# Layer border: the down-projection in two parts around the next queries, mixer tiles and the turning of the later rows moved into the next layer's first step

## The chip, the cores and the metric

The kernel runs on the 8 cores of one Trainium2 chip. Each core computes two of the sixteen sequences on its own; weights are repeated on every core and nothing is exchanged. The time is the device time of the slowest core, in microseconds (us). In each core TensorE (PE, with its weight loads PEld) does the matmuls and transposes, VectorE (DVE), ScalarE (ACT) and GpSimd (POOL) the rest, and SyncE (SP) issues most of the transfers. Each engine works through its own list of instructions in order; semaphores make one wait for another.

## What is computed

The program has a first block (a chunked attention with memory, gated by a mixture of experts) and a second block, in which the change lies. The second block takes `xn`, a layernorm of x, and computes two things from it, cut here to their core:

```python
s = _L1_attn_ref(xn, ...)     # the mixer: 16 heads of 64, causal, softmax over the queries, then z @ W_o.T + b_o
g = _silu(_L1_ffn_ref(xn, ...))
x = x + s * g

# _L1_ffn_ref: two layers, one after the other
for l in range(2):
    h = shift_token(x)        # the upper 64 channels come from the row before
    q, k, v = split(h @ wqkv) # 8 heads of 64
    q, k = rotary(l2norm(q) * qs, l2norm(k) * ksc)
    x = x + local_attention(q, k, v) @ wo      # window of 64, looks one window back
    h = layernorm(shift_token(x)) * lg + lb
    a, g = split(h @ w1 + b1)
    x = x + (a * gelu(g)) @ w2 + b2
```

The mixer doesn't depend on the two layers, and its work is spread between theirs.

## The kernel before, in words

A core's rows are two sequences of 512, so 8 tiles of 128 rows: tiles 0 to 3 are sequence 0, tiles 4 to 7 (the "later" rows, `LATER` = 1) are sequence 1. The residual of the two-layer part is `xc`. PSUM has 8 banks of 512 float32 columns, all named `bank`; the local attention uses 0 to 3, the mixer 4 to 7. The order of the work is written out by hand, engine by engine, and there is no planner.

**A layer's attention** (`attentions`, steps `i`, one for each tile). In step i PE does the local scores of tile i, the queries and keys of tile i + 2 (`queries_keys`, helper `project_local`, L720), the values of tile i + 2, turns weights and heads, and so on. One head pair p of the mixer runs in each step beside it: `f_scores` in three units (L1303 and the mask at L1306), the maxima on DVE (L1575), the exponentials on ACT (L1453), the values (`f_values_in`, L1287), and `project_pair` (L712) for the next pair. In layer 1 the pairs are 8 to 15, the steps start at i = 0 with pair 8, and the queries of tiles 0 and 1 are done ahead, in the border.

**The border between the layers** (`between_layers`). The feed-forward of sequence 0 ends, its result is added to `xc` (`fed_forward`, L1740), and those rows are transposed ("turned", `shifted_turning`, L1758) so that the next layer's queries can start, while the feed-forward of sequence 1 still runs. That one consists of three parts f of an up-projection (`up_part`, L1692, twice 3 matmuls of 512 columns), a gelu on ACT for each (L1719), a product on DVE for each (L1734, releases `u_ready`), and the down-projection (`down`, L1700, 4 matmuls for each f, which show as 8 records in the trace). Between these PE does the queries, keys and values of tiles 0 and 1 of the next layer, and the mixer's output projection of sequence 0 (`mixer_output`, L1063, four tiles n of 8 matmuls, 16 records each), which DVE takes with the bias (`take_mixer`, L1072). Here `z` are the semaphores of the layer that ends and `y` those of the next ("second_..." in the lists of instructions).

**The chain of one tile's queries.** ACT copies and squares the two banks (`take_qk`, L730 and L733); DVE sums the squares (L753, L754), turns half a rotation (L745) and multiplies by the cosines (L760), all in `cosines`; POOL turns the other half (L745) and takes the power -1/2 (L113), both in `rotate`; DVE adds (`rotated`, L1223) and scales (`unit`, L1230, releases `qk_ready`); PE turns the heads (`turn_heads`, L1189), ACT takes them (`take_turned`, L1198 to L1204), and then the scores can run (L1316, L1320). `take_qk` of tile t waits until DVE and POOL have used tile t - 1, since there is one buffer.

**The turning of rows.** `hH` and `hL` are the high and low parts of the turned and shifted rows, which every projection reads. ACT writes `hH` from PSUM (`shifted_high`, L195 and L196), DVE subtracts it to get `hL` (`shifted_low`, L105). For the later rows this stands in the border, though the first tile that reads them is tile 4, in step 2.

**The weights of the next layer** are split in two parts as well: ACT makes the high part (L1669), POOL the low part (`next_low`, L105, `w12L`).

## Time and profile before

| | us |
|---|---|
| median of 3 runs | 598.95 (598.52 to 628.84) |
| the profiled execution, its own time | 598.51 |
| its span on the slowest core, core 1 | 596.7 |
| spans of the eight cores | 592.2 to 596.7 |

| engine, core 1 | busy us | share of the span | instructions |
|---|---|---|---|
| PE | 526.2 | 88% | 4784 |
| PEld | 420.5 | 70% | 4784 |
| DVE | 474.0 | 79% | 875 |
| ACT | 353.0 | 59% | 838 |
| POOL | 233.3 | 39% | 159 |

The span is the time from the first to the last instruction on the core. The first block and the start of the second take up to about 240 us, layer 0 of the second block runs to about 390 us, the border to about 424 us, and layer 1 fills the rest. A row of a timeline has its start and its length in us; the square brackets tell how long the engine had been idle before it, and for whom. Matmuls overlap, so lengths add up to more than the time; in the chain of waits each piece has only the time until the next. The granted clock of TensorE is 1.00 at 2.4 GHz and 0.50 at 1.2 GHz, and a value between them is a mean over the stretch.

### The profile page before, as it was taken

The page shows a single profiled execution, that of the slowest core. Times are in us where ns is not written, and L with a number is a line of the kernel's source. Part 1 is how long each engine was busy: PE and PEld are TensorE (multiplying, and loading weights), DVE is VectorE, ACT ScalarE, POOL GpSimd, SP SyncE. Part 2 cuts the span into 40 slices and gives each one's busy share as a digit, 9 for nine tenths or more (in the row PEclk, how much of TensorE's full clock was granted, in tenths as well). Part 3 has the DMA queues.
Part 4 walks back from the last instruction along what each step waited for, and adds up shares of the span by engine and source line. Part 5 has one row for each costly group of instructions (what it writes and reads, how often), then busy time and mean ns, then how long its engine had stood idle before and what let it go on. Part 6 is the DMA issues. An engine that isn't in the chain of part 4 may idle for free.

```text
span 596.7 us, 12389 instructions; the slowest of 8 cores (592.2 to 596.7 us)
## 1 busy us (share of the span) xinstructions
PE 526.2 (88%) x4784; PEld 420.5 (70%) x4784; DVE 474.0 (79%) x875; ACT 353.0 (59%) x838; POOL 233.3 (39%) x159
## 2 busy tenths in 40 slices
PE   7859999999828979589999989888889999989894
PEld 6749999999725668356766666667656777666684
DVE  4899999999979787978888876566888888866243
ACT  3717876766532454467767766653667678756423
POOL 2404384342208443555454430414355555501111
PEclk8878999999965895979999999998999999989899
DMA  7494100000002000100000002000000000000001
GB/s 208 107 314 123 64 2 21 1 1 2 2 2 87 3 1 0 28 20 19 20 19 12 9 20 80 2 1 9 19 20 20 20 19 19 20 1 1 1 1 35
DMA packets 13387, 20.16 MB, mean 34 GB/s; under 512 B 3081, under 2 KB 8594, under 8 KB 13330
## 3 DMA queue, kind: packets, MB, share of 16 engines
q1 hardware_dynamic: 13330, 19.38, 11.5%
q8 instruction: 38, 0.62, 0.4%
q14 instruction: 19, 0.16, 0.1%
HBM read 13.81 MB, written 0.52 MB: 24 GB/s over the span
## 4 chain that ended last, share of the span: by engine, by line
PE 42%; DVE 12%; ACT 9%; issue 6%; POOL 1%; POOLq 0%; ACTq 0%; DVEq 0%
PE bank L1303 6%; PE bank L1045 5%; PE bank L720 4%; ACT early L1453 4%; PE bank L1063 2%; PE bank L1692 2%; PE bank L1700 2%; PE bank L1333 2%; PE bank L1287 2%; PE bank L1375 2%; PE bank L1306 2%; DVE nmax L1575 2%; PE bank L1352 2%; PE bank L712 1%; PE bank L869 1%
## 5 line engine op out<-in xcount | busy, mean ns | idle before, releaser
L1453 ACT ACTIVATE early<-bank,nmax 128x512 f32<-128x512 f32 (+3 forms) x128 | 66.1, 525 | 82.3 <-PE bank L1045 43.8
L745 POOL TENSOR_TENSOR work<-work,sint 128x512 f32<-128x512 f32 x28 | 36.4, 1318 | 94.0 <-ACT work L730 91.6
L608 PE MATMUL bank<-w,turned 128*128 128x128 f32 x576 | 71.9, 279 | 0.0
L1575 DVE TENSOR_REDUCE nmax<-bank 128x2 f32<-128x1024 f32 (+1 forms) x64 | 51.2, 821 | 24.9 <-PE bank L1306 24.5
L461 ACT ACTIVATE turned<-bank,b 128x256 f32<-128x256 f32 x144 | 56.5, 477 | 22.9 <-PE bank L595 22.9
L608 PEld LDWEIGHTS bank<-w,turned 128*128 128x128 f32 x576 | 68.9, 195 | 1.1 <-ACT turned L461 0.8
L113 POOL TENSOR_TENSOR nrm<-nrm,minus_half 128x16 f32<-128x16 f32 x16 | 58.8, 3675 | 3.7 <-DVE nrm L754 2.4
L554 POOL TENSOR_TENSOR acc<-acc,ys 128x256 f32<-128x256 f32 x32 | 26.4, 824 | 56.7 <-ACT ys L471 56.4
L1537 POOL TENSOR_TENSOR early<-v,rsum 128x512 f32<-128x512 f32 x16 | 27.2, 1700 | 54.0 <-DVE rsum L1582 54.0
L595 PE MATMUL bank<-xH,w1H 128*128 128x256 f32 x144 | 44.0, 306 | 0.6 <-POOL w1L L105 0.6
L1045 PE MATMUL bank<-early 128*64 128x512 f32 (+3 forms) x256 | 41.5, 445 | 0.2 <-DVE kL L106 0.2
L595 PE MATMUL bank<-xL,w1H 128*128 128x256 f32 x144 | 40.9, 284 | 0.0
L595 PE MATMUL bank<-xH,w1L 128*128 128x256 f32 x144 | 40.9, 284 | 0.0
L1303 PE MATMUL bank<-qH,kH 64*128 64x512 f32 (+3 forms) x128 | 27.0, 419 | 14.1 <-ACT early L1453 10.4
L409 DVE TENSOR_TENSOR turned<-turned,s 128x256 f32<-128x256 f32 x64 | 37.7, 629 | 0.0
L406 DVE TENSOR_TENSOR s<-mu,kc 128x256 f32<-128x256 f32 x64 | 35.6, 597 | 0.0
L1303 PEld LDWEIGHTS bank<-qH,kH 64*128 64x128 f32 x128 | 12.2, 187 | 30.2 <-ACT early L1453 19.9
L595 PEld LDWEIGHTS bank<-xH,w1H 128*128 128x128 f32 x144 | 27.8, 193 | 1.1 <-ACT late L445 1.0
L471 ACT ACTIVATE ys<-bank,cw 128x128 f32<-128x128 f32 x72 | 22.6, 367 | 9.4 <-PE bank L608 9.0
L595 PEld LDWEIGHTS bank<-xH,w1L 128*128 128x128 f32 x144 | 27.8, 193 | 0.0
L595 PEld LDWEIGHTS bank<-xL,w1H 128*128 128x128 f32 x144 | 27.6, 192 | 0.0
L400 DVE TENSOR_TENSOR s<-turned,kac 128x256 f32<-128x256 f32 x64 | 27.2, 465 | 0.0
(275 smaller groups left out, 1495.6 us busy)
## 6 DMA issues: line engine op xcount, KB each, us to landing
v2s<-v SPq DMA_DIRECT2D x30, 130.0 KB, 2.3
w_raw<-in_w SPq DMA_DIRECT2D x3, 768.0 KB, 6.8
w<-in_w SPq DMA_DIRECT2D x3, 768.0 KB, 7.2
early<-early SPq DMA_DIRECT2D x8, 128.0 KB, 2.8
wqkv_raw<-in_wqkv SPq DMA_DIRECT2D x1, 768.0 KB, 5.2
turned<-in_wqkv SPq DMA_DIRECT2D x1, 768.0 KB, 5.5
x<-in_x SPq DMA_DIRECT2D x2, 256.0 KB, 3.8
woT<-in_woT SPq DMA_DIRECT2D x1, 512.0 KB, 8.0
```

The source lines that it names most:

```text
L113: return e.tensor_tensor(a, a, exponent, ALU.pow)
L400: ins = e.tensor_tensor(W3, M3, of_halves("kac", h, t).unsqueeze(2).broadcast_to(shape), ALU.mult)
L406: ins = e.tensor_tensor(W3, u.unsqueeze(3).broadcast_to(shape), of_halves("kc", h, t).unsqueeze(2).broadcast_to(shape), ALU.mult)
L409: ins = e.tensor_tensor(M, M, W, ALU.add)
L461: e.activation(m["hact"][:, i % 2, f, :], m["bank"][:, 2 * (i % 2) + f // 2, (f % 2) * GC:(f % 2 + 1) * GC], ACT.Silu, bias=m["b1"][:, x * ...
L595: ins = e.matmul(m["bank"][:, 2 * (i % 2) + f // 2, (f % 2) * GC:(f % 2 + 1) * GC], w[:, x, f * P:(f + 1) * P], group(t, g), start=(j == 0 ...
L608: ins = e.matmul(m["bank"][:, 4 + i % 2, n * P:(n + 1) * P], m["hact"][:, i % 2, f, n * P:(n + 1) * P], m["w2"][:, x, f, :], start=(f == 0 ...
L745: return e.tensor_tensor(o[:, :, :, a:a + half], r[:, :, :, half - a:2 * half - a], m["sint"][:, l, :, t % NT, a:a + half].unsqueeze(2).br ...
L1045: ins = e.matmul(m["bank"][h * DH1:(h + 1) * DH1, KEY_BANK, k * P:T], m["vs1"][:, k, h * DH1:(h + 1) * DH1], m["p1"][:, h, KOFF[k]:KOFF[k] ...
L1303: e.matmul(m["bank"][:, FS + h, AT[k]:AT[k] + KLEN[k]], kk[rows, k * P:(k + 1) * P], qq[rows, k * P:T], start=(i == 0), stop=True, skip_gr ...
L1453: ins = e.activation(m["p1"][:, h, KOFF[k]:KOFF[k] + KLEN[k]], m["bank"][:, FS + h, AT[k]:AT[k] + KLEN[k]], ACT.Exp, bias=m["nmax"][:, p % ...
L1575: ins = e.tensor_reduce(m["nmax"][:, p % 2, k, :], m["bank"][:, FS:FS + 2, AT[k]:AT[k] + KLEN[k]], AX.X, ALU.max, negate=True)
```

## The change

- On PE in the border the second up-projection part of the later rows comes ahead of the queries of tile 0. The down-projection is cut: parts 0 and 1, then the queries and keys of tile 1, then part 2. Mixer tile 0 follows, then the values of tile 1, the turning of heads of tile 0, and mixer tile 1.
- Mixer tiles 2 and 3 move into step 0 of layer 1, between the queries of tile 2 and the second unit of `f_scores`. Their taking on DVE moves to behind the second maxima of step 0.
- The turning of the later rows moves from the border to the end of step 0. ACT now copies the turned rows into a staging tile in SBUF (the later half of `s1`, free at that time), and from there into `hH`; POOL and no longer DVE makes `hL`, from the staging tile.
- ACT and DVE follow in their orders: gelu 1 and product 1 come ahead of the taking and the cosines of tile 0.
- The waits follow: queries of tile 3 wait until ACT has emptied the bank of the turned rows (`hT_high`), the first scores of the mixer no longer wait for `hT_low`, and PE leaves the border only when the later rows are added (`ff_ready`).

PE's list in the border, from the last matmul of the values of tile 0 on, before. L1700 with `w22` is the down-projection, L1063 with `woT1` a mixer tile, and L720 the queries:

```order
L720 MATMUL bank<-wqkv2H,hL 128x512
L1700 MATMUL bank<-w22,work 128x128 [waits u_ready]
L1700 MATMUL bank<-w22,work 128x128 x3
L1700 MATMUL bank<-w22,work 128x128 [waits u_ready]
L1700 MATMUL bank<-w22,work 128x128 x3
L1700 MATMUL bank<-w22,work 128x128 [waits u_ready]
L1700 MATMUL bank<-w22,work 128x128 x3
L1063 MATMUL bank<-woT1,late 128x128 [waits f_z_ready]
L1063 MATMUL bank<-woT1,late 128x128 x7
L720 MATMUL bank<-wqkv2H,hH 128x512 [waits second_raw_ready,second_square_ready,second_v_ready,second_hT_low]
```

The same place of the changed kernel, right behind the values of tile 0; L1729 is now the down-projection:

```order
L1729 MATMUL bank<-w22,work 128x128 [waits u_ready]
L1729 MATMUL bank<-w22,work 128x128 x3
L1729 MATMUL bank<-w22,work 128x128 [waits u_ready]
L1729 MATMUL bank<-w22,work 128x128 x3
L720 MATMUL bank<-wqkv2H,hH 128x512 [waits second_raw_ready,second_square_ready,second_v_ready,second_hT_low]
L720 MATMUL bank<-wqkv2L,hH 128x512
L720 MATMUL bank<-wqkv2H,hL 128x512
L720 MATMUL bank<-wqkv2H,hH 128x512
L720 MATMUL bank<-wqkv2L,hH 128x512
L720 MATMUL bank<-wqkv2H,hL 128x512
L1729 MATMUL bank<-w22,work 128x128 [waits u_ready]
L1729 MATMUL bank<-w22,work 128x128 x3
```

The queries of tile 1 now stand ahead of the last part of the down-projection, and the mixer tile behind it.

PE's list in step 0 of layer 1, from the end of the queries of tile 2 to the second unit of the mixer's scores (384 columns), before:

```order
L720 MATMUL bank<-wqkv2L,hH 128x512
L720 MATMUL bank<-wqkv2H,hL 128x512
L1303 MATMUL bank<-qH,kH 128x384 [waits f_p_ready]
L1303 MATMUL bank<-qH,kH 128x384
L1303 MATMUL bank<-qL,kH 128x384 x2
```

And in the changed kernel, where L1068 is the mixer's output and L1315 the scores:

```order
L720 MATMUL bank<-wqkv2L,hH 128x512
L720 MATMUL bank<-wqkv2H,hL 128x512
L1068 MATMUL bank<-woT1,late 128x128 [waits f_z_ready]
L1068 MATMUL bank<-woT1,late 128x128 x15
L1315 MATMUL bank<-qH,kH 128x384 [waits f_p_ready]
L1315 MATMUL bank<-qH,kH 128x384
L1315 MATMUL bank<-qL,kH 128x384 x2
```

Two mixer tiles, 16 matmuls, now stand ahead of the second unit.

DVE's list in the border of the changed kernel, from products 0 and 1 (L1764) to the adding of the later rows (L1770); of before it differs in that product 1 stood beside product 2, behind the cosines (L760):

```order
L1764 SCALAR_TENSOR_TENSOR work<-bank,b,work 128x512 [waits up_done,gelu_ready] x2
L753 TENSOR_REDUCE nrm<-work 128x16 [waits second_square_ready]
L754 TENSOR_SCALAR nrm<-nrm 128x16 [waits ff_chain]
L745 TENSOR_TENSOR work<-work,sint 128x16x32 [waits second_raw_ready]
L760 TENSOR_TENSOR work<-work,cost 128x1024 [waits ff_chain]
L1764 SCALAR_TENSOR_TENSOR work<-bank,b,work 128x512 [waits up_done,gelu_ready]
L1237 TENSOR_TENSOR work<-work 128x1024 [waits kbd_ready,tables_ready]
L1244 TENSOR_TENSOR work<-work,nrm 128x1024 [waits y_added,y_scaled]
L1770 TENSOR_TENSOR xc<-xc,bank 128x512 [waits bias_added,down_done]
```

Product 2 alone is left behind the cosines; `rotated` (L1237) and `unit` (L1244) still follow it.

The diff, without the hunk headers' context that doesn't matter:

```diff
--- before.py
+++ after.py
@@ -764,6 +764,11 @@
+def staged(m, s):
+    return rows_of(m, "s1", s).rearrange("p n d -> p (n d)")
 def chunk_attention(nc, block, m, f, z):
     GROUPS = ((0, NT, 6), (NT, TT - 1, 0), (TT - 1, TT, 4))
@@ -1155,8 +1160,17 @@
     e.wait_ge(z["square_ready"], 2 * (t + 1))
+def shifted_turning(e, m, z, s, bank):
+    for n in range(NT):
+        ins = e.transpose(m["bank"][:, bank, n * P:(n + 1) * P], m["xc"][:, s * NT + n, :], m["ident"][:])
+    ins.then_inc(z["xT_in_psum"], 1)
 def queries_keys(e, m, z, l, t):
-    if l:
+    if l and t == 3:
+        e.wait_ge(z["hT_high"], 2)
+    elif l:
         e.wait_ge(z["hT_low"], t // NT + 1)
     if t >= 1:
         e.wait_ge(z["v_ready"], t)
@@ -1291,8 +1305,6 @@
         def f_scores(p, u):
             if u == 0:
                 e.wait_ge(f["f_qk_low"], 2 * p + 2)
-            if u == 0 and l and p == NHP * l:
-                e.wait_ge(z["hT_low"], NB)
             if p or u:
                 e.wait_ge(f["f_p_ready"], NU * p + u)
@@ -1386,6 +1398,8 @@
                     pair_values(e, m, f, p - 1, FIRST_KEYS)
             if i + 2 < TT and (l or i + 2):
                 queries_keys(e, m, z, l, i + 2)
+            if i == 0 and l:
+                mixer_output(e, m, f, l - 1, range(2, NT))
             if i == TT - 1:
                 e.wait_ge(z["x_ready"], NT)
@@ -1424,6 +1438,9 @@
                 if i == TT - 1:
                     e.wait_ge(z["h_ready"], 1)
                 project_pair(e, m, f, p + 1)
+            if i == 0 and l:
+                wait_taken(e, z, 2)
+                shifted_turning(e, m, z, LATER, B + 1)
             if 0 <= i - 2 < TT:
                 output(i - 2)
             if i == TT:
@@ -1523,6 +1540,13 @@
                 f_high(p + 1)
             if p is not None and 0 <= i < TT - 1:
                 exps(i)
+            if i == 0 and l:
+                half, stage = D // 2, staged(m, LATER)
+                e.wait_ge(z["xT_in_psum"], 2)
+                e.activation(stage[0:half], m["bank"][0:half, B + 1, :], ACT.Copy)
+                e.activation(stage[half:D, 1:T], m["bank"][half:D, B + 1, 0:T - 1], ACT.Copy).then_inc(z["hT_high"], 1)
+                e.wait_ge(z["hT_high"], 2)
+                e.activation(m["hH"][:, LATER, :], stage, ACT.Copy).then_inc(z["hT_high"], 1)
         take_pair(e, m, f, LAST_PAIR)
         load_table(e, m, ACT.Gelu)
@@ -1553,6 +1577,9 @@
                 rsqrt(e, m, m["r1"][:, 0:NT]).then_inc(z["rstd_ready"], 1)
             if i in pair_of:
                 f_scale(pair_of[i])
+            if i == 0 and l:
+                e.wait_ge(z["hT_high"], 3)
+                split(e, m["hH"][:, LATER, :], m["hL"][:, LATER, :], staged(m, LATER)).then_inc(z["hT_low"], 1)
             if i == TT and l + 1 < DEPTH:
                 next_low(e, m, z, 0)
         e.wait_ge(z["h_ready"], 1)
@@ -1626,6 +1653,8 @@
                 soften(i)
             if p is not None:
                 f_maxima(p, 1)
+            if i == 0 and l:
+                take_mixer(e, m, f, l - 1)
             if i == TT - 1:
                 e.wait_ge(z["h_ready"], 1)
@@ -1693,13 +1722,14 @@
         ins.then_inc(z["up_done"], 1)
-def down(e, m, z, l, s):
-    for f in range(NFB):
+def down(e, m, z, l, s, parts=range(NFB)):
+    for f in parts:
         e.wait_ge(z["u_ready"], NFB * s + max(f, 1) + 1)
         for n in range(NT):
             ins = e.matmul(m["bank"][:, 4 * s, n * P:(n + 1) * P], m["rows"][s][2][:, f, n * P:(n + 1) * P], m["w22"][:, l, f, :],
                            start=(f == 0 and n == 0), stop=(f == NFB - 1), skip_group_check=True)
-    ins.then_inc(z["down_done"], 1)
+    if parts[-1] == NFB - 1:
+        ins.then_inc(z["down_done"], 1)
 def first_feed_forward(e, m, z, l):
@@ -1751,38 +1781,29 @@
     normed_rows(e, m, LATER).then_inc(z["hn_ready"], 1)
-def shifted_turning(e, m, z, y, s, bank):
-    e.wait_ge(z["ff_ready"], s + 1)
-    for n in range(NT):
-        ins = e.transpose(m["bank"][:, bank, n * P:(n + 1) * P], m["xc"][:, s * NT + n, :], m["ident"][:])
-    ins.then_inc(y["xT_in_psum"], 1)
 def between_layers(nc, block, m, f, z, y, l):
-    TURNED_ROWS = (LOCAL_TURN_BANK, 4 * LATER + 1)
     @block.tensor
     def _(e):
         first_feed_forward(e, m, z, l)
-        shifted_turning(e, m, z, y, 0, TURNED_ROWS[0])
+        e.wait_ge(z["ff_ready"], 1)
+        shifted_turning(e, m, y, 0, LOCAL_TURN_BANK)
         e.wait_ge(z["hnT_low"], LATER + 1)
         e.wait_ge(f["f_z_ready"], NHP * (l + 1))
         up_part(e, m, z, LATER, 0)
+        up_part(e, m, z, LATER, 1)
         e.wait_ge(z["next_low"], 1)
         queries_keys(e, m, y, l + 1, 0)
-        up_part(e, m, z, LATER, 1)
         up_part(e, m, z, LATER, 2)
         values(e, m, y, 0)
-        down(e, m, z, l, LATER)
+        down(e, m, z, l, LATER, range(0, 2))
+        queries_keys(e, m, y, l + 1, 1)
+        down(e, m, z, l, LATER, range(2, NFB))
         mixer_output(e, m, f, l, range(0, 1))
-        queries_keys(e, m, y, l + 1, 1)
-        shifted_turning(e, m, z, y, LATER, TURNED_ROWS[1])
-        mixer_output(e, m, f, l, range(1, 2))
         values(e, m, y, 1)
         turn_heads(e, m, y, 0)
-        mixer_output(e, m, f, l, range(2, NT))
+        mixer_output(e, m, f, l, range(1, 2))
+        e.wait_ge(z["ff_ready"], NB)
     @block.scalar
     def _(e):
@@ -1792,10 +1813,10 @@
         e.wait_ge(z["hnT_in_psum"], LATER + 1)
         scaled_rows(e, m, l, LATER, 4 * LATER + 1).then_inc(z["hnT_ready"], 1)
         e.wait_ge(y["xT_in_psum"], 1)
-        shifted_high(e, m, 0, TURNED_ROWS[0]).then_inc(y["hT_high"], 1)
+        shifted_high(e, m, 0, LOCAL_TURN_BANK).then_inc(y["hT_high"], 1)
         gelu_part(e, m, z, l, LATER, 0)
+        gelu_part(e, m, z, l, LATER, 1)
         take_qk(e, m, y, 0)
-        gelu_part(e, m, z, l, LATER, 1)
         gelu_part(e, m, z, l, LATER, 2)
         e.wait_ge(y["proj_done"], 3)
         take_values(e, m, y, 0)
@@ -1803,8 +1824,6 @@
         next_high(e, m, z, 1)
         take_qk(e, m, y, 1)
         load_table(e, m, ACT.Exp)
-        e.wait_ge(y["xT_in_psum"], 2)
-        shifted_high(e, m, LATER, TURNED_ROWS[1]).then_inc(y["hT_high"], 1)
         e.wait_ge(y["proj_done"], 6)
         take_values(e, m, y, 1)
         e.wait_ge(z["next_low"], 2)
@@ -1824,28 +1843,24 @@
     def _(e):
         link = chained(e, z["ff_chain"])
-        def shifted(s):
-            e.wait_ge(y["hT_high"], s + 1)
-            for part in ("hH", "hL"):
-                e.memset(m[part][D // 2:D, s, 0:1].bitcast(F32), 0.0)
-            shifted_low(e, m, s, TURNED_ROWS[s]).then_inc(y["hT_low"], 1)
         later_norms(e, m, z, link, l)
         fed_forward(e, m, z, 0)
         row_parts(e, m, z, LATER)
-        shifted(0)
+        e.wait_ge(y["hT_high"], 1)
+        for part in ("hH", "hL"):
+            e.memset(m[part][D // 2:D, 0, 0:1].bitcast(F32), 0.0)
+        e.memset(staged(m, LATER)[D // 2:D, 0:1], 0.0)
+        shifted_low(e, m, 0, LOCAL_TURN_BANK).then_inc(y["hT_low"], 1)
         product(e, m, z, l, LATER, 0)
+        product(e, m, z, l, LATER, 1)
         cosines(e, m, y, link, l + 1, 0)
-        product(e, m, z, l, LATER, 1)
         product(e, m, z, l, LATER, 2)
         rotated(e, m, y, 0)
         unit(e, m, y, 0)
         fed_forward(e, m, z, LATER)
         cosines(e, m, y, link, l + 1, 1)
-        shifted(LATER)
         rotated(e, m, y, 1)
         unit(e, m, y, 1)
-        take_mixer(e, m, f, l)
     @block.sync
     def _(e):
```

## Rows read from the trace of the kernel before

**Rows 1.** view of all cores: span and mean granted clock of each.

```profile
core 1: 596.7 us, clock 0.935
```

**Rows 2.** the chain that ended last, core 1: start, length in us, what.

```profile
395.44 2.69 PE bank L1700 x24
...
405.53 1.23 DVE nrm L753
...
408.73 0.76 DVE work L1734
...
415.89 1.39 PE bank L720 x6
...
...
420.20 0.87 PE bank L1189 x8
421.08 3.57 PE bank L1063 x32
...
427.26 1.24 DVE nmax L1575
```

**Rows 3.** timeline of PE, core 1: start, length, what, count, idle before.

```profile
402.47 0.47 PE L720 MATMUL bank<-wqkv2H,hH 128*128 128x512 f32 x1 [0.19 <-DVE hL L105]
...
409.53 4.57 PE L1700 MATMUL bank<-w,work 128*128 128x128 f32 x24 [2.04 <-DVE work L1734]
...
417.12 0.60 PE L1758 MATMUL bank<-ident,xc 128*128 128x128 f32 x4
...
424.49 0.59 PE L1316 MATMUL bank<-local,identb 128*128 128x512 bf16 x2
...
430.10 0.45 PE L1303 MATMUL bank<-qH,kH 64*128 64x384 f32 x2 [1.43 <-ACT early L1453]
...
439.30 0.61 PE L1316 MATMUL bank<-local,identb 128*128 128x512 bf16 x2
...
441.32 0.50 PE L1303 MATMUL bank<-qH,kH 64*128 64x512 f32 x2 [0.38 <-DVE kL L106]
```

**Rows 4.** windows, core 1: stretch, busy us of each engine, granted clock, DMA share, GB/s.

```profile
410.00:412.00 2.00, 2.00 (x12) 2.00 (x11) 1.97 (x3) 0.00 (x0) 2.00 (x2) 0.50 0.00 0
```

**Rows 5.** timeline of PE, core 2: the same places.

```profile
410.70 2.94 PE L1700 MATMUL bank<-w,work 128*128 128x128 f32 x24 [2.04 <-DVE work L1734]
...
424.03 0.59 PE L1316 MATMUL bank<-local,identb 128*128 128x512 bf16 x2
...
440.82 0.61 PE L1316 MATMUL bank<-local,identb 128*128 128x512 bf16 x2
```

**Rows 6.** timeline of DVE, core 1.

```profile
410.05 1.22 DVE L1223 TENSOR_TENSOR work<-work 128x1024 f32<-128x1024 f32 x1
411.30 2.72 DVE L1230 TENSOR_TENSOR work<-work,nrm 128x1024 f32<-128x1024 f32 x1
...
426.08 0.69 DVE L1072 TENSOR_TENSOR s<-bank,bo 128x512 f32<-128x512 f32 x1
...
433.29 0.83 DVE L754 TENSOR_SCALAR nrm<-nrm 128x16 f32<-128x16 f32 x1
```

**Rows 7.** timeline of POOL, core 1.

```profile
407.04 3.29 POOL L113 TENSOR_TENSOR nrm<-nrm,minus_half 128x16 f32<-128x16 f32 x1 [0.67 <-DVE nrm L754]
410.30 2.64 POOL L105 TENSOR_TENSOR w12L<-turned,w12H 128x768 fp32r<-128x768 f32 x1
...
431.59 2.50 POOL L745 TENSOR_TENSOR work<-work,sint 128x512 f32<-128x512 f32 x2 [8.09 <-ACT work L730]
...
447.19 2.51 POOL L745 TENSOR_TENSOR work<-work,sint 128x512 f32<-128x512 f32 x2 [6.96 <-ACT work L730]
```

**Rows 8.** timeline of ACT, core 1.

```profile
420.11 0.58 ACT L195 ACTIVATE hH<-bank 64x512 fp32r<-64x512 f32 x1
...
444.20 0.69 ACT L1453 ACTIVATE early<-bank,nmax 128x512 f32<-128x512 f32 x1 [2.86 <-PE bank L1045]
```

**Rows 9.** all instructions on tile w12L: duration in ns min/median/max, first and last start.

```profile
L105 POOL TENSOR_TENSOR w12L<-w_raw,w12H x1: 1812/1812/1812, 216.7 to 216.7; 128x768 fp32r<-128x768 f32 x1
```

## The prediction

> **What bounds the kernel now.** I read the view of all cores first: the slowest is core 1 with 596.7 us [rows 1], and its profiled execution took 598.51 us, 0.44 below the median of 598.95. The sum is made against 598.51. Then I read the chain that ended last, only where the diff lies. It goes from DVE's sum of squares of tile 0 at 405.53 to the product at 408.73, and stays with PE from the down-projection on until the mixer's two last tiles end at 424.65 [rows 2]. The reader should see that the border is a row of PE work with one hole, and that the hole's end is a product that stood behind the cosines of tile 0.
>
> The timeline of PE gives the hole: 2.04 us idle ahead of the down-projection at 409.53. It then took 4.57 us for its 24 records [rows 3]; the same 24 took 2.69 in the chain for sequence 0 [rows 2]. The windows view says why: the granted clock was 0.50 from 410 to 412, which is 1.2 GHz, after PE had been idle [rows 4]. So the hole costs 2.04 + (4.57 - 2.69) = 3.92 us on core 1. On core 2, with the same hole, the down-projection took 2.94 and hardly lost clock [rows 5]. In step 0 of layer 1 the second unit of scores comes after 1.43 us of idle PE, waiting for exponentials [rows 3].
>
> **The border on PE, part by part.** No matmul is added or removed, so I count what becomes of the gaps.
>
> Up part 1 now comes ahead of the queries of tile 0. Before, these waited for `hL` until 402.47, with 0.19 of idle time [rows 3]; with the tail of the last matmul, some 0.16, PE could have started the next at 402.1. An up part is six matmuls of 512 columns like the six of the queries, 1.39 us [rows 2]. So up part 1 fills the wait (0.35 gained) and the queries start at 402.1 + 1.4 = 403.5, 1.0 later. Everything that hangs on them moves by 1.0: the sum of squares from 405.53 to 406.5, the end of the cosines from 408.73 to 409.75. Of the products, 1 is done before all this and only product 2 (0.76 [rows 2]) still stands behind: its end is 410.45.
>
> PE's values of tile 0 ended at 407.3 before (409.53 - 2.04, less such a tail), and now at 407.0. Down parts 0 and 1 have their products and follow at once, 16 records at 2.69 / 24 = 0.112, 1.8 us, to 408.8. The queries of tile 1 follow, 1.4, to 410.2. Down part 2 waits for product 2: a gap of 0.35. It runs to 411.4, mixer tile 0 (half of 3.57 [rows 2]) to 413.2, the values of tile 1 (half of the queries, 0.7) to 413.9.
>
> Turning the heads of tile 0 needs `unit` on DVE. `rotated` starts behind product 2 at 410.45 and takes 1.22 [rows 6]. `unit` took 2.72 here, and POOL's split `w12L` beside it 2.64 [rows 6, 7], whereas the same split took 1.81 where nothing met it [rows 9], and `rotated`, an instruction of the same size as `unit`, 1.22. I read that as the one waiting for the other: the split waits for `rotated`, then `unit` for the split, 1.5 too long. It repeats: POOL's power ends at 407.04 + 1.0 + 3.29 = 411.3 [rows 7], the split waits until 411.7, ends at 413.5, and `unit` at 414.75. So PE waits 0.9 for the turning, which takes 0.87 [rows 2]; mixer tile 1 ends at 417.4.
>
> The Trainium skill (SBUF — State Buffer, Who interferes with whom) has the rule for this: a DVE instruction with two SBUF inputs and a GpSimd instruction that reads SBUF exclude each other for a whole instruction. The trace agrees, with 2.72 against 1.22. It speaks against the new split of `hL` on POOL: by the rule that one could hold up a `unit` by its whole length.
>
> The taking of tile 0's heads by ACT is three copies, each 0.58 at most by L195 [rows 8], so 1.7 in all; it runs beside mixer tile 1 (1.8) and is covered, and without the tile it would stand on the path. The local scores of tile 0 start at 417.5, against 424.49 [rows 3]: 7.0 earlier.
>
> **Step 0.** PE came to the end of the queries of tile 2 at 430.10 - 1.43 = 428.7 [rows 3], 428.4 without the last matmul's tail. From the local scores to there it is 3.9 us as before: 421.4. The mixer tiles 2 and 3 take 3.57, to 425.0, and the second unit of scores follows. Before it started at 430.10 [rows 3]: 5.1 earlier.
>
> Does the exponential chain allow it? DVE: adding the later rows (0.7) from 414.75, the cosines of tile 1 (3.3, by 405.53 to 408.73), `rotated` 1.25, then `unit`, which waits for POOL's power (sum of squares at 416.9 plus 3.3), so it ends at 421.5. The first maxima start there, 5.75 before their 427.26 [rows 2]. From them to a possible second unit it was 430.10 - 427.26 = 2.84, so 424.35. PE's 425.0 is later, with 0.65 to spare.
>
> By gaps the same sum: gone are 2.04, 1.88, 0.35, 1.43 and the turning of the later rows, which is now later (4 transposes, 0.43 by the start of the next matmul [rows 3]); new are 0.35 and 0.9. That gives 6.13 - 1.25 = 4.9, near enough to 5.1. I take 4.9.
>
> What comes later in step 0:
> - The taking of the mixer on DVE, 0.69 [rows 6], now stands between the second maxima and the cosines of tile 2, on the chain to the third maxima. Against it, DVE's small L754 took 0.83 there [rows 6], beside POOL's two L745 from 431.59 [rows 7]. These move by 5.75, DVE only by 4.9 less 0.65, so they end ahead of L754, which falls back to some 0.17. Between 0 and 0.65 is lost; I take 0.3.
> - The turning of the later rows comes ahead of the local scores of tile 1 at 439.30, 0.43 late. The scores of pair 9 behind it were waiting 0.38 for DVE [rows 3]; 0.1 is left.
> - ACT: three copies of the size of L195, 0.58 each [rows 8], 1.7 in all. They fit into ACT's 2.86 us of idle time ahead of 444.20 [rows 8], which hides them; what exceeded it would delay all the exponentials of step 1.
> - POOL's new split of 512 columns (1.2 to 1.8, by L745 at 1.25 a piece [rows 7] and `w12L`) starts when ACT's copies end, at 444.20 - 2.86 + 1.7 = 443.0 in the old times. POOL was idle for 6.96 ahead of 447.19 [rows 7], and DVE then does maxima from PSUM, so nothing waits for it. Its first reader is in step 2. DVE is rid of the same work in the border.
>
> **The sum:** 4.9 - 0.3 - 0.1 = 4.5 us. 598.51 - 4.5 = 594.0.
>
> **The rivals.**
> - *The clock falls elsewhere.* The new gaps are 0.9 and, in step 0, the wait for the third unit that stays. Core 2 took 440.82 - 424.03 = 16.8 us for step 0 [rows 5], core 1 439.30 - 424.49 = 14.8 [rows 3]: a fall there costs 2.0. It would leave 2.5, 596.0. For it: core 2 fell there, with holes of 1.4. Against it: one of step 0's holes is filled.
> - *The shared path of DVE and POOL costs more.* After `w12L` POOL has L745 of tile 1 ready, whose input now comes early. If that goes first too, `unit` ends 1.3 later, the turning with it: 595.3, and the hole of 2.2 us ahead of the turning is as long as the one removed.
> - *More is gained.* Cores that lost the clock in step 0, such as core 2, gain those 2.0 as well, and if the slowest core is spared a fall later on, the time is 592.0.
> - *Slower: the mixer tiles in step 0 cost more than the border gives.* They put 3.57 into a hole of 1.43. This decides as soon as the local scores of tile 0 start less than 2.2 us earlier, after 422.3. If the turning of heads stays where it was (420.2 [rows 2]), held by `unit`, they start at 422.8: the second unit is at 430.3, 0.2 late, and with 0.65 for the taking the time is 599.4. Against it: `unit` would have to slip by over 5 us.
>
> **How the numbers follow.** The forecast has 0.50 (592.3 to 595.5: without the 0.3, or with all of it and a longer wait for `unit`), the fallen clock 0.20, the shared path 0.10, more gained 0.12, slower 0.08. The predicted time is 594.0. The range runs from 591.6, just below the larger gain, to 597.6, a fallen clock and a longer `unit` together; the slower case lies outside. Over 2% is 12 us, about what a measurement of this kernel can tell from no change, and none of the cases comes near it: faster 0.01, same 0.97, slower 0.02.
>
> **What would show it.** PE without a hole ahead of the down-projection, and its 24 records at 2.4 GHz; a wait of about 0.35 ahead of its last 8, and of 0.9 ahead of the turning of heads; `unit` of tile 0 again near 2.7; no idle time ahead of the second unit of scores; from the turning of sequence 0's rows to the local scores of tile 1 about 36 us. The prediction is wrong if the clock falls in the border nevertheless, if the first maxima wait more than 0.65 longer than reckoned, or if ACT's copies delay step 1.

## The result, and the profile after

The changed kernel took 591.90 us (median of 4 runs, 590.19 to 593.10) against 598.74 of the kernel before: ratio 0.9886, 95% interval 0.9854 to 0.9917, so 5 to 9 us less. That is 1.1%, clear of the noise and below the 2% that the prediction counts as faster. The forecast was 594.0, its range 591.6 to 597.6. The profiled execution took 593.1 us, 5.4 less than that of the kernel before.

In later comparisons most executions of every kernel had one die at a mean clock near 0.91 and were some 9 us longer, so the experiments are read from the mean span of the cores at a clock over 0.925: 594.4 us for the kernel before (142 such cores) and 588.5 for the changed one (74) in one comparison, a gain of 5.9 with a standard error of 0.3. The ratio of the times in that comparison, 0.995 with an interval from 0.9874 to 1.0027, could not tell the gain from none.

The view of all cores, answering to [rows 1]:

```profile
core 1: 587.6 us, clock 0.941
...
core 5: 591.3 us, clock 0.942
```

The slowest core is now core 5. Core 1, on which the forecast was made, went from 596.7 to 587.6. The cores of one execution differ by 9 us, mostly ahead of the change (the turning of sequence 0's rows starts between 393.0 and 400.2 us), so I measure the change over a stretch that holds it and little else: from that turning to the local scores of tile 2. On core 1 it was 56.0 us before and is 50.6 now, 5.4 less. Over the eight cores the mean went from 56.6 to 50.8, 5.8 less.

Of core 1's 9.1 us of span the other 3.7 lie outside: 0.8 ahead of the turning, and 2.9 behind the scores of tile 2. There it had run at 1.2 GHz twice (granted clock 0.50 from 530 to 532 us and from 554 to 556), and in the same places the clock is 1.00 now. On a mean of the cores the two parts outside give 0.2 and 0.4.

The parts of the stretch, on core 1 in us from the turning (398.90 before, 398.14 now):

| | before | after | earlier by | forecast |
|---|---|---|---|---|
| scores of tile 0 | 25.59 | 18.14 | 7.45 | 7.0 |
| second unit of the mixer's scores | 31.20 | 25.82 | 5.38 | 4.9 to 5.1 |
| scores of tile 1 | 40.40 | 35.41 | 4.99 | 4.4 |
| scores of the next pair | 42.42 | 36.97 | 5.45 | 4.5 |

(The third forecast is the prediction's 36 us from the turning.) The timeline of PE, core 1 of the changed kernel, answering to [rows 3]:

```profile
406.10 1.95 PE L1729 MATMUL bank<-w,work 128*128 128x128 f32 x16
407.81 0.48 PE L720 MATMUL bank<-wqkv2H,hH 128*128 128x512 f32 x1
...
409.68 1.16 PE L1729 MATMUL bank<-w,work 128*128 128x128 f32 x8 [0.25 <-DVE work L1764]
410.67 1.95 PE L1068 MATMUL bank<-woT,late 128*128 128x128 f32 x16
...
413.56 1.09 PE L1203 MATMUL bank<-ident,work 128*128 128x128 f32 x8 [0.24 <-DVE work L1244]
414.49 1.95 PE L1068 MATMUL bank<-woT,late 128*128 128x128 f32 x16
416.28 0.59 PE L1328 MATMUL bank<-local,identb 128*128 128x512 bf16 x2
...
420.30 3.73 PE L1068 MATMUL bank<-woT,late 128*128 128x128 f32 x32
423.96 0.44 PE L1315 MATMUL bank<-qH,kH 64*128 64x384 f32 x2
...
427.28 0.39 PE L1315 MATMUL bank<-qH,kH 64*128 64x256 f32 x2 [1.57 <-ACT early L1470]
...
433.11 0.60 PE L1166 MATMUL bank<-ident,xc 128*128 128x128 f32 x4
433.55 0.59 PE L1328 MATMUL bank<-local,identb 128*128 128x512 bf16 x2
...
435.11 0.50 PE L1315 MATMUL bank<-qH,kH 64*128 64x512 f32 x2
```

The hole of 2.04 us ahead of the down-projection has become two waits of 0.25 and 0.24. The 16 records of parts 0 and 1 follow the values without idle time and give way to the queries after 1.71 us. The second unit (384 columns) starts right behind the mixer tiles, where 1.43 us were idle. One large hole is left, 1.57 ahead of the third unit.

The windows of the same core, where [rows 4] had 0.50:

```profile
410.00:412.00 2.00, 2.00 (x20) 2.00 (x19) 1.97 (x2) 1.98 (x4) 2.00 (x2) 1.00 0.00 0
```

DVE of core 1, answering to [rows 6] (L1244 is `unit`, L1602 the maxima, L1077 the taking of the mixer):

```profile
409.54 1.21 DVE L1237 TENSOR_TENSOR work<-work 128x1024 f32<-128x1024 f32 x1
410.79 2.72 DVE L1244 TENSOR_TENSOR work<-work,nrm 128x1024 f32<-128x1024 f32 x1
...
420.04 1.22 DVE L1602 TENSOR_REDUCE nmax<-bank 128x2 f32<-128x1024 f32 x1
...
425.00 0.96 DVE L1602 TENSOR_REDUCE nmax<-bank 128x2 f32<-128x768 f32 x1 [1.35 <-PE bank L1318]
425.87 0.68 DVE L1077 TENSOR_TENSOR s<-bank,bo 128x512 f32<-128x512 f32 x1
...
427.72 0.17 DVE L754 TENSOR_SCALAR nrm<-nrm 128x16 f32<-128x16 f32 x1
```

POOL of core 1, answering to [rows 7]:

```profile
410.45 1.98 POOL L105 TENSOR_TENSOR w12L<-turned,w12H 128x768 fp32r<-128x768 f32 x1
...
424.36 2.49 POOL L745 TENSOR_TENSOR work<-work,sint 128x512 f32<-128x512 f32 x2 [5.57 <-ACT work L730]
...
436.90 1.27 POOL L105 TENSOR_TENSOR hL<-s,hH 128x512 fp32r<-128x512 f32 x1 [2.90 <-ACT hH L1549]
440.98 2.53 POOL L745 TENSOR_TENSOR work<-work,sint 128x512 f32<-128x512 f32 x2 [2.81 <-ACT work L730]
```

And ACT, answering to [rows 8], behind its three new copies:

```profile
436.20 0.63 ACT L1549 ACTIVATE hH<-s 128x512 fp32r<-128x512 f32 x1
437.99 0.69 ACT L1470 ACTIVATE early<-bank,nmax 128x512 f32<-128x512 f32 x1 [1.17 <-PE bank L1050]
```

`unit` again takes 2.72, beside a split of 1.98. L754 takes 0.17 where it took 0.83, for POOL's two L745 now end before it. ACT is still idle for 1.17 after its copies, so these delay nothing, and POOL's new split lies between two idle stretches.

### The profile page after: what moved, and what is told of

It reads as the page before. It is cut to its first block, busy times and chain, and to the rows that moved or that the text cites. A ratio compares the mean times of both kernels' runs of the same rounds, so it can differ in the third digit from the quotient of the medians.

```text
span 591.3 us, 12390 instructions; the slowest of 8 cores (582.5 to 591.3 us)
## 1 busy us (share of the span) xinstructions
PE 523.9 (89%) x4784; PEld 419.2 (71%) x4784; DVE 475.0 (80%) x872; ACT 353.6 (60%) x839; POOL 235.5 (40%) x160
## 4 chain that ended last, share of the span: by engine, by line
PE 41%; DVE 14%; ACT 8%; issue 6%; POOL 0%; ACTq 0%; POOLq 0%; DVEq 0%
PE bank L1315 6%; PE bank L1050 5%; ACT early L1470 4%; PE bank L720 3%; PE bank L1721 3%; PE bank L1301 2%; PE bank L1068 2%; PE bank L1318 2%; PE bank L1387 2%; PE bank L712 2%; PE bank L1345 2%; DVE nmax L1602 2%; PE bank L1364 2%; PE bank L1332 2%; PE bank L1203 1%
## 5 line engine op out<-in xcount | busy, mean ns | idle before, releaser
L608 PEld LDWEIGHTS bank<-w,turned 128*128 128x128 f32 x576 | 70.1, 198 | 3.6 <-issue 2.7
L1602 DVE TENSOR_REDUCE nmax<-bank 128x2 f32<-128x1024 f32 (+1 forms) x64 | 51.2, 821 | 24.1 <-PE bank L1318 23.7
L745 POOL TENSOR_TENSOR work<-work,sint 128x512 f32<-128x512 f32 x28 | 37.2, 1347 | 83.5 <-ACT work L730 81.3
L461 ACT ACTIVATE turned<-bank,b 128x256 f32<-128x256 f32 x144 | 56.6, 481 | 22.4 <-PE bank L595 22.4
L1561 POOL TENSOR_TENSOR early<-v,rsum 128x512 f32<-128x512 f32 x16 | 27.2, 1700 | 51.8 <-DVE rsum L1609 51.8
L1315 PE MATMUL bank<-qH,kH 64*128 64x512 f32 (+3 forms) x128 | 26.8, 415 | 10.5 <-ACT early L1470 8.2
L400 DVE TENSOR_TENSOR s<-turned,kac 128x256 f32<-128x256 f32 x64 | 32.7, 549 | 0.0
L406 DVE TENSOR_TENSOR s<-mu,kc 128x256 f32<-128x256 f32 x64 | 32.3, 546 | 0.0
L1315 PEld LDWEIGHTS bank<-qH,kH 64*128 64x128 f32 x128 | 12.0, 184 | 25.9 <-ACT early L1470 17.3
```

The costliest lines, as they stand in the source:

```text
L400: ins = e.tensor_tensor(W3, M3, of_halves("kac", h, t).unsqueeze(2).broadcast_to(shape), ALU.mult)
L406: ins = e.tensor_tensor(W3, u.unsqueeze(3).broadcast_to(shape), of_halves("kc", h, t).unsqueeze(2).broadcast_to(shape), ALU.mult)
L461: e.activation(m["hact"][:, i % 2, f, :], m["bank"][:, 2 * (i % 2) + f // 2, (f % 2) * GC:(f % 2 + 1) * GC], ACT.Silu, bias=m["b1"][:, x * ...
L608: ins = e.matmul(m["bank"][:, 4 + i % 2, n * P:(n + 1) * P], m["hact"][:, i % 2, f, n * P:(n + 1) * P], m["w2"][:, x, f, :], start=(f == 0 ...
L745: return e.tensor_tensor(o[:, :, :, a:a + half], r[:, :, :, half - a:2 * half - a], m["sint"][:, l, :, t % NT, a:a + half].unsqueeze(2).br ...
L1315: e.matmul(m["bank"][:, FS + h, AT[k]:AT[k] + KLEN[k]], kk[rows, k * P:(k + 1) * P], qq[rows, k * P:T], start=(i == 0), stop=True, skip_gr ...
```

## The experiments

Spans are the means over the cores read, against the kernel before in the same comparison; "local" is the stretch from the turning to the scores of tile 2, the mean of eight cores (56.6 before); "unit 2" is the second unit on core 1.

| kernel | cores read | span against before | local | unit 2 |
|---|---|---|---|---|
| changed kernel, again | 74 | -5.9 | 51.0 | 25.9 |
| one, mixer in the border | 24 | -3.6 | 53.8 | 27.4 |
| two, turning in the border | 46 | -4.5 | 53.6 | 27.7 |
| three, only the mixer moved | 32 | +0.7 | 58.4 | 33.6 |
| four, hole filled | 29 | -1.7 | 56.3 | 29.6 |
| five, three holes filled | 44 | -2.3 | 54.5 | 29.6 |
| six, down-projection whole | 62 | -4.4 | 52.6 | 26.8 |
| seven, up part behind | 32 | -3.2 | 53.8 | 29.2 |
| eight, split behind `unit` | 78 | -6.4 | 50.9 | 25.5 |
| nine, eight with a filled hole | 28 | -7.5 | 50.4 | 25.5 |
| ten, third mixer tile later | 40 | -6.0 | 50.8 | 24.8 |
| eleven, eight and ten together | 52 | -5.9 | 51.5 | 25.5 |

The standard error of a span is 0.2 to 0.5, that of a difference 0.3 to 0.5. The stretch and "unit 2" come from one profiled execution of each kernel. The changed kernel stands in one comparison, with runs five, eight and ten; one to four, and six, seven, nine and eleven, are two others, so their spans are set beside its -5.9 across comparisons. Spans and local stretches go together, though most spans gain somewhat more (up to 1.5). The ratios of times that were given (six 0.9845, eight 0.9941, nine 0.9894, eleven 0.9993) have intervals 1.2 to 3.3 points wide and don't rank the kernels.

**The changed kernel, again**, as the measure for the runs beside it.

> The changed kernel as it is, to stand beside the experiments of the same call. In its own measurement it was 0.9886 of the kernel before; the same is expected. Its way from the turning of sequence 0's rows to the local scores of tile 2 was 50.6 us on six of eight cores, against 56.0 to 57.7 before.

Its second units repeat the first profile to 0.06 us on every core. The stretch of about 50.6 us was, in the first profile, that of five cores and not six; two had 50.9 and one 51.5, here three have 51.5 to 51.8.

**One: the mixer tiles stay in the border.** In `between_layers` of the changed kernel:

```diff
-        mixer_output(e, m, f, l, range(1, 2))
+        mixer_output(e, m, f, l, range(1, NT))
```

with the taking back at the border's end.

> The changed kernel with mixer tiles 2 and 3 and their taking back in the border; the cut down-projection and the late turning stay. My theory: the tiles belong into step 0 because they fill the hole of 1.43 us ahead of the second unit of scores. Back in the border they move the local scores of tile 0 by 3.6 us, the first maxima then wait for PE, the hole of 1.4 comes back and with it, on some cores, a fall of the clock in step 0 worth 2.0. From 591.9 that gives 593.3 to 595.3, and from the turning of sequence 0's rows to the local scores of tile 1 about 37 us instead of 35.4. Rival: the tiles are PE work wherever they stand, and the order of the border alone gives the gain: 591.9, and 35.4.

PE, core 1:

```profile
428.27 0.44 PE L1315 MATMUL bank<-qH,kH 64*128 64x384 f32 x2 [1.43 <-ACT early L1468]
```

The hole of 1.43 us is back, the second unit comes 1.5 later, the span is 2.3 longer than the changed kernel's (differences to before: -3.6 and -5.9). The stretch is 2.8 longer, about twice the hole, since the clock falls behind it on seven of eight cores: from the second unit to the scores of tile 1 core 1 took 11.1 us, and core 7, which kept the clock, 9.6 as in the changed kernel. I had expected about 37 us to the scores of tile 1; it was 38.4 on core 1.

**Two: the turning of the later rows stays in the border**, with its copies on ACT and its subtraction on DVE ahead of `rotated`.

> The changed kernel with the turning of the later rows back in the border (PE at its very end, ACT's two copies behind the taking of the heads, DVE's two subtractions ahead of the rotation of tile 1); the rest stays. My theory: PE pays 0.44 us in the border and saves as much in step 0, DVE pays 1.5 us of which most falls on time it has; 592 to 593. Rival: DVE is what sets the first maxima of step 0, so that its 1.5 us come in full and the late turning gave that share of the gain: 593.4 and more, with the second unit of scores 1 us or more later than in the changed kernel.

DVE and PE, core 1:

```profile
417.95 0.06 DVE L1853 MEMSET hH<- 64x1 f32 x1 [0.87 <-ACT hH L196]
...
418.04 1.39 DVE L105 TENSOR_TENSOR hL<-bank,hH 64x512 fp32r<-64x512 f32 x2
```

```profile
419.52 0.50 PE L1315 MATMUL bank<-qH,kH 64*128 64x512 f32 x2 [1.40 <-issue]
```

The second unit comes 1.9 later, as the rival said, but not by the rival's way. The turned rows lie in bank 5, which is one of the mixer's, so the run also has the old wait of the mixer's first scores for `hT_low` back. DVE's subtraction ends at 419.43, and PE, idle for 1.40, starts these scores at 419.52. With the 0.43 of the turning that makes the 1.9. From there on PE has no idle time up to the second unit at 425.63. The first maxima, at 421.97, would have allowed it at 424.8 (2.84 later, as the prediction reckons), so they don't set it. The larger part of what moving the turning gives is thus this wait of PE for DVE, not the maxima. Behind it the clock fell on five of eight cores (0.50 from 430 to 432 on core 1), at 1.5 us each.

**Three: only the mixer tiles are moved**, in the kernel before.

> The kernel before with one edit: mixer tiles 2 and 3 and their taking move into step 0. My theory: the hole of 1.43 in step 0 is filled, the one in the border and its slow clock stay. DVE's rotation and scaling of tile 1 then set the first maxima, 1.2 us earlier than before, and the clock no longer falls in step 0 (2.0 on five of eight cores): 597.5 by the first alone, 595.5 with the second. Rival, the slower one of my prediction: 3.6 us of matmuls go ahead of the second unit while the border isn't shorter by more than it was, 599 or more.

PE, core 1:

```profile
418.00 1.95 PE L1063 MATMUL bank<-woT,late 128*128 128x128 f32 x16
...
423.66 0.76 PE L1316 MATMUL bank<-local,identb 128*128 128x512 bf16 x2 [2.14 <-ACT turned L1204]
424.35 1.98 PE L1320 MATMUL bank<-turned 64*64 64x128 f32 x32
```

This is the slower rival with its mechanism: the scores of tile 0 come 1.3 earlier, less than the 2.2 from which it decides, and the second unit 2.4 later. The two mixer tiles had covered the taking of heads; without them PE idles 2.14 us there, and the 32 small matmuls behind took 1.98 against 1.10 in the changed kernel. The span is 0.7 longer than before, with an error of 0.5, the local stretch 1.8. My theory for this run, a gain of 1 to 3 us, was wrong. I take from it that mixer tile 1 behind the turning of heads, a line that seemed only to follow, is what makes the move pay; no run leaves out that line alone.

**Four: the hole filled with 13 matmuls that nobody reads**, in the kernel before, ahead of its down-projection.

```diff
+FILL = 13
+        keep_clock(e, m, LOCAL_TURN_BANK, FILL)
         down(e, m, z, l, LATER)
```

> The kernel before with 13 small matmuls (64 x 64) of no use put into PE's hole ahead of the down-projection of the later rows; they take about 1.9 of its 2.04 us, so that the hole in the work stays and only the idle time goes. My theory: the clock then stays at 2.4 GHz, the down-projection takes 2.7 to 2.9 us on all cores instead of 4.57 on six of eight, and the local scores of tile 0 follow 1.6 to 1.9 us earlier: 597.0. Rival: the clock costs nothing because DVE's 2.72 us scaling ends at the same time and sets what follows: 598.7.

PE's timeline and windows, core 1, and the third unit on core 2:

```profile
407.16 2.94 PE L1701 MATMUL bank<-w,work 128*128 128x128 f32 x24 [0.40 <-DVE work L1735]
...
426.11 0.44 PE L1304 MATMUL bank<-qH,kH 64*128 64x384 f32 x2 [1.44 <-ACT early L1454]
```

```profile
426.00:428.00 2.00, 1.83 (x11) 1.22 (x11) 1.73 (x2) 2.00 (x5) 0.40 (x1) 0.85 0.00 0
428.00:430.00 2.00, 1.16 (x6) 0.56 (x6) 1.97 (x3) 1.73 (x6) 2.00 (x2) 0.50 0.00 0
```

```profile
428.27 0.58 PE L1304 MATMUL bank<-qH,kH 64*128 64x256 f32 x2 [1.33 <-ACT early L1454]
```

The down-projection took 2.94 on every core and the scores of tile 0 came 1.6 earlier on core 1, but then the clock fell in step 0 on all eight. On cores 1 and 3 it fell behind the hole of 1.44, on the other six by the end of the next one, 1.33 ahead of the third unit. It took 16.8 to 16.9 us from the scores of tile 0 to those of tile 1, where core 1 had 14.8. In the profiled execution the gain is mostly given back, with the local stretch 0.3 shorter; the mean span is 1.7 shorter (error 0.5), so the two measures don't agree on how much is left.

**Five: three holes filled**, the same and 9 and 8 matmuls ahead of the second and the third unit in step 0.

> The kernel before with small matmuls of no use in three holes of PE: 13 in the border as before, and 9 and 8 ahead of the second and the third unit of scores in step 0. With the border's hole alone filled, the clock stayed up in the border and fell in step 0 on all eight cores, so nothing was gained. My theory: a fall of the clock follows a group of holes, and it only moved; with all three filled it falls nowhere here, step 0 takes 14.9 us on every core and not 16.9, and the way from the turning to the local scores of tile 2 is 54.2 to 54.6 us against 56.0 to 57.7, so 2 us off the time. Rival: the step takes 16.9 us for another reason than the clock (the exponentials), and the fillers only delay: 56.2 or more and no gain.

```profile
427.86 0.45 PE L1304 MATMUL bank<-qH,kH 64*128 64x384 f32 x2 [0.25 <-ACT early L1458]
```

Both gains now stand on every core: the down-projection at 2.94 and step 0 at 14.8. The local stretch is 2.2 shorter, the span 2.3, and the ratio of the times is 0.9959 (interval 0.9944 to 0.9973). That is what the clock alone cost the kernel before, on a mean of the cores, with every wait still in place. By the span it is only 0.6 more than with one hole filled, which the errors (0.5 and 0.4) don't separate; by the stretch 1.8 more.

**Six: the down-projection whole**, ahead of the queries of tile 1.

```diff
-        down(e, m, z, l, LATER, range(0, 2))
+        down(e, m, z, l, LATER)
         queries_keys(e, m, y, l + 1, 1)
-        down(e, m, z, l, LATER, range(2, NFB))
```

> The changed kernel, but the down-projection of the later rows stays whole and stands ahead of the queries of tile 1, as before. Theory (the cut only matters because product 2 comes late): the down-projection's last 8 records wait for product 2 with the queries not in between. In the changed kernel they wait 0.25 us behind 1.4 us of queries, so here the wait is about 1.6 us, in one piece, and the queries follow it: what hangs on these (tile 1's chain) comes 1.4 to 1.6 later. The turning of heads of tile 0 waits for `unit`, not for PE, and PE's slack there is short (0.24): scores of tile 0 about 1.3 later (19.5 us after the turning of sequence 0's rows instead of 18.15), second unit 27.2 instead of 25.84, and the clock may fall once again behind the 1.6 us hole, which would cost up to 2. Span about 1.3 to 2 longer than the changed kernel's. Rival (`unit` is late anyway, the hole only moves): scores of tile 0 within 0.3 of 18.15 and no difference in the span.

```profile
411.20 1.16 PE L1729 MATMUL bank<-w,work 128*128 128x128 f32 x8 [1.63 <-DVE work L1764]
```

The wait for product 2 is 1.63 in place of 0.25, as the queries no longer cover it. The scores of tile 0 come 1.0 later and the second unit 1.0, and seven of eight cores then took 18.2 to 18.7 us for the way to the scores of tile 1 (17.3 in most cores of the changed kernel): a fall of the clock that the cut had kept away on most cores. I had expected the scores of tile 0 1.3 later. Together it is 1.5 us, in the span as in the stretch.

**Seven: up part 1 behind the queries**, with gelu 1 and product 1, as in the kernel before.

> The changed kernel with up part 1 back behind the queries of tile 0, and gelu 1 and product 1 back behind the taking and the cosines of tile 0. Theory (the hole ahead of the down-projection was product 1 standing behind the cosines): the first down records wait about 1.7 to 2 us for products 1 and 2, after the values of tile 0, in one piece, and the clock falls there or in step 0. `unit` comes no earlier, since products 1 and 2 both stand ahead of it: it comes about 0.4 earlier or at the same place (the cosines 1.0 earlier, product 1 0.76 later). Scores of tile 0 then 0.5 to 2.5 later than 18.15, by whether the clock falls, and 52 to 53 us to the scores of tile 2 instead of 50.6: span 1.5 to 2.5 longer. Rival (the gain is from what moved into step 0, the order of up part and queries is worth nothing): scores of tile 0 within 0.3 of 18.15 and the span unchanged.

PE and DVE, core 1:

```profile
406.01 3.10 PE L1729 MATMUL bank<-w,work 128*128 128x128 f32 x16 [2.04 <-DVE work L1764]
```

```profile
405.21 1.40 DVE L1764 SCALAR_TENSOR_TENSOR work<-bank,b,work 128x512 f32<-128x512 f32 x2
```

The whole hole of 2.04 is back, to the hundredth, with both products behind the cosines, and so is the slow clock: 3.10 for 16 records (2.05 on cores 5 and 7, which kept it). The second unit comes 3.4 later, on those two cores 1.8. My figure of 0.5 to 2.5 was too small: I had reckoned the hole but only part of the clock. By the stretch, the place of product 1 (run seven), that of the mixer tiles (one) and that of the turning (two) are worth 2.5 to 2.8 us each, of 5.6 in all; they overlap in the clock, which falls again when any one of them is undone.

**Eight: POOL's split of the next weights waits for `unit`.** One line on POOL ahead of the split:

```diff
+        e.wait_ge(y["qk_ready"], 1)
```

> The changed kernel with one more wait: POOL's split of the next layer's weights (w12L) waits until DVE has scaled tile 0. My theory: scaling and split exclude each other; with the split behind it, the scaling takes 1.22 us and not 2.72, ends 1.5 us earlier, and PE's wait ahead of the turning of heads is gone. What comes next is PE's own row of work, so that only 0.2 to 0.5 us of it reach the second unit of scores (25.8 after the turning of sequence 0's rows in the changed kernel). Rival: the 2.72 us have another cause (the source that POOL's power writes), and stay.

**Nine: the same with nine matmuls that nobody reads ahead of the third unit.**

> The changed kernel with two additions: POOL's split of the next weights waits until `unit` of tile 0 is done, and nine matmuls that nobody reads stand ahead of the third unit of scores in step 0, where PE idled 1.57 us. Theory: `unit` near 1.2, second unit 0.4 earlier (25.5 instead of 25.84), and no core shows 18.2 instead of 17.3 from the scores of tile 0 to those of tile 1, as some cores did: about 50.4 to the scores of tile 2 on every core, 0.2 to 0.8 less than the changed kernel, the span less by the same. Rival (as in the run with the split alone, the wait only moves on to the first maxima and POOL's power): second unit 25.5, but scores of tile 2 at 50.6 to 50.8 and the span unchanged within 0.3.

DVE and POOL of run nine, core 1; run eight has the same lengths:

```profile
411.27 1.23 DVE L1244 TENSOR_TENSOR work<-work,nrm 128x1024 f32<-128x1024 f32 x1
...
415.07 2.18 DVE L760 TENSOR_TENSOR work<-work,cost 128x1024 f32<-128x1024 f32 x1
...
420.11 1.22 DVE L1244 TENSOR_TENSOR work<-work,nrm 128x1024 f32<-128x1024 f32 x1 [1.53 <-POOL nrm L113]
```

```profile
412.58 1.83 POOL L105 TENSOR_TENSOR w12L<-turned,w12H 128x768 fp32r<-128x768 f32 x1 [1.62 <-DVE work L1244]
414.36 1.80 POOL L745 TENSOR_TENSOR work<-work,sint 128x512 f32<-128x512 f32 x1
416.13 3.88 POOL L113 TENSOR_TENSOR nrm<-nrm,minus_half 128x16 f32<-128x16 f32 x1
```

`unit` takes 1.23 and PE's wait ahead of the heads is gone, but POOL's split begins 1.7 later, counted from the turning, and its L745 1.5 later; that now meets DVE's cosines (2.18 in place of 1.23), the power after it takes 3.88 and not 3.27 and ends 0.8 later, and `unit` of tile 1 waits 1.53 for it. The first maxima are later than in the changed kernel, counted from the turning (22.65 against 21.90). Of 1.5 us taken from `unit`, 0.35 reach the second unit.

The filled hole goes with the rest. In one profiled execution each, in the changed kernel one core of eight took 18.2 us from the scores of tile 0 to those of tile 1, in its second comparison three, in run eight four (18.2 to 18.8); in run nine none, all 17.4. Core 3 of the changed kernel shows what that is (timeline, then windows, of PE):

```profile
424.01 0.39 PE L1315 MATMUL bank<-qH,kH 64*128 64x256 f32 x2 [1.56 <-ACT early L1470]
```

```profile
426.00:428.00 2.00, 2.00 (x12) 2.00 (x11) 0.68 (x2) 1.22 (x6) 2.00 (x1) 0.50 0.36 84
```

Behind the hole of 1.56 us it ran at 1.2 GHz, core 1 with the same list and hole (1.57) at 2.4. Run nine has the shortest stretch, 50.4, and the largest gain of span: 7.5, against 5.9 of the changed kernel, a difference of 1.6 with a standard error of 0.5 across two comparisons. By its stretch I expect 0.7 of it at most to last. The ratio of its times, 0.9894 with an interval from 0.9728 to 1.0059, can't confirm it.

**Ten: the third mixer tile behind the second unit**, with its taking.

> The changed kernel with mixer tile 3 moved once more, from ahead of the second unit of scores to ahead of the third, where PE still has a hole of 1.57 us, and DVE's taking behind the cosines of tile 2. My theory: the two tiles together hold up the second unit by about 1.1 us, since the exponentials it waits for are ready then; with one tile it starts 24.8 us after the turning of sequence 0's rows and not 25.8, and the local scores of tile 2 come 0.6 to 0.9 us earlier. Rival: with less in the first hole the clock falls in step 0 again, and the step gets 1.4 to 2.0 us longer.

DVE of run ten, core 1:

```profile
425.54 0.85 DVE L754 TENSOR_SCALAR nrm<-nrm 128x16 f32<-128x16 f32 x1
426.31 1.21 DVE L760 TENSOR_TENSOR work<-work,cost 128x1024 f32<-128x1024 f32 x1
427.44 0.68 DVE L1077 TENSOR_TENSOR s<-bank,bo 128x512 f32<-128x512 f32 x1
```

The second unit came 1.1 earlier, as expected, but the 0.6 to 0.9 that I had expected for the scores of tile 2 did not come, and none of it reached the scores of tile 1: DVE's work is the same, L754 meets POOL's L745 again, and PE then waited 0.66 for the taking. The rival failed too: with holes of 0.64 and 0.66 in place of the one of 1.57, all eight cores took 17.4 to 17.5 us for the step.

**Eleven: eight and ten together, the turning ahead of the next pair's projection.**

> The changed kernel with three edits together: POOL's split of the next weights waits for `unit` of tile 0; the third mixer tile stands behind the second unit of scores in step 0 and its taking with it, as in the run with that tile later; the turning of the later rows stands ahead of the projection of the next pair. Theory (DVE's and POOL's chain to the third maxima sets step 0, not PE): second unit at 24.4 (0.4 + 1.1 earlier than 25.84), but scores of tile 1 no earlier than 35.2 and scores of tile 2 at 50.5 to 50.8, span unchanged within 0.5. Rival (PE's own work sets step 0): scores of tile 1 and of tile 2 earlier by 0.8 to 1.5, span shorter by the same.

```profile
422.36 0.44 PE L1315 MATMUL bank<-qH,kH 64*128 64x384 f32 x2 [1.82 <-ACT early L1472]
```

The second unit stood at 25.5 and not at 24.4: run ten's gain needs early first maxima, and run eight makes them late. PE waits 1.82 there, holes are now in two places, and the stretch is 51.5. My reading that the edits would add was wrong for the second unit. Nothing reaches the end, as expected, but the stretch is longer than the 50.5 to 50.8 that I gave.

## Why the prediction was right, and where it was off

By mechanism the forecast held: the border's hole, its slow clock and the hole ahead of the second unit are gone. By size it gave too little. The profiled execution, 593.1, lies in the forecast's 592.3 to 595.5; the median, 591.90, lies below it, at the 592.0 of "more gained". The steps:

- **The hole and its clock** (2.04 and 1.88 gone): right that both go, on every core; run seven brings both back, and runs four and five take the clock away alone. The 1.88 is too large. It sets the 4.57 of a timeline, which has the tail of the last matmul in it, against 2.69 of the chain, which has not. Like for like it is 4.57 - 2.94 = 1.63, and by just that much core 2, which kept 1.00 throughout, had reached the scores of tile 0 sooner than core 1 (23.96 against 25.59 us from the turning).
- **The wait for product 2** (0.35): 0.25. Run six shows what the cut covers, 1.4.
- **The wait ahead of turning the heads** (0.9): 0.24, the largest miss. `unit` took the 2.72 that was forecast, but began and ended earlier than reckoned: counted from the turning it ended at 15.4 us, the prediction's 414.75 being 15.85. The split was through 1.68 after `rotated` and not 1.8, `rotated` began 0.15 sooner, and `unit` ran only 1.08 beyond the split. PE came 0.2 later than reckoned. Small roundings, each towards more waiting, in a difference of two long chains.
- **The second unit without a hole** (1.43 gone, PE 0.65 behind the exponentials): right that nothing is idle there. The slack was 1.1, as run ten shows by using it.
- **The taking of the mixer on DVE** (0.3 lost): nothing. L754 went from 0.83 to 0.17 and the taking cost 0.68. The two cancel. The prediction had both terms (0.69 against 0.66) and still took 0.3, the middle of 0 and 0.65, for which it gives no reason. From the second unit to the scores of tile 1 it is 9.59 us against 9.20 before, which is the turning of 0.44 and nothing of the taking.
- **The turning in step 0** (0.1): right within 0.1. 0.44 more stand there and the wait of 0.38 for `kL` behind it [rows 3] is gone.
- **ACT's copies and POOL's split hidden**: right, with 1.17 and 2.81 us of idle time left behind them.

On core 1 the sum is 5.4 where 4.5 was forecast. The wait for the heads gives 0.66 of the difference, the taking 0.3, the product 0.1 and the turning, whose 0.1 was not lost either, 0.1; less the 0.25 by which the clock's term was too large. The rival "more gained" is partly true beside the forecast: five cores had lost the clock in step 0 before, two of which kept it in the border and three of which lost it in both. Their step 0 went from 16.2 to 16.8 us with a hole of 1.43 to 17.3 with 3.57 of mixer work more in it. So the mean core gained 5.8, the later comparison gives 5.9, and what the first measurement shows beyond it (6.8, interval 5 to 9) is within its interval. The rival's other condition, a core spared a fall later on, came true for core 1 (its 2.9 us behind the stretch) and on the mean of the cores for 0.4 us only. Whether that belongs to the change is open: behind the scores of tile 2 the cores took 138.6 to 141.9 us before and 138.6 to 140.6 after.

The rival of the fallen clock is true in part too: one to three cores of eight fell in step 0, at 0.9 and not 2.0 each. The shared path of DVE and POOL did not become the bound: POOL's L745 stayed behind the split, with 2.25 us beside `unit`. The slower rival was not realised, but run three shows that the mechanism is there.

The Trainium skill (SBUF — State Buffer, Who interferes with whom) counts a `tensor_scalar` that may use both port pairs among the instructions that GpSimd can block for a whole instruction. The trace agrees, with L754 at 0.17 alone and 0.83 to 0.86 beside POOL's L745.

## What to carry to other kernels

Look at what stands behind an instruction that releases the bound engine: here one product of 0.7 us behind the cosines of another chain cost 2 us of idle PE and, on most cores, 1.6 more of clock. When a hole is closed, look for the next smaller one, since the slow clock can go there: in the profiled executions only the run with all three holes filled, and the changed kernel with its last hole filled or split in two (nine and ten), kept step 0 at full clock on every core. And when work is moved away, ask what it covered: two mixer tiles that filled one hole opened another where they had stood.
